# The product that spreads the routing weights over the experts' rows, contracted over 128 rows in place of 16

### What does this kernel compute?

```python
# flat: the 1024 tokens after layernorm, 256 wide; 8 experts of inner width 176, top 2
g = flat @ shared_gate.T
u = flat @ shared_up.T
shared_out = jax.nn.sigmoid(g) * u @ shared_down.T
weights = jax.nn.softmax(flat @ router_w.T, axis=-1)
top_w, top_idx = jax.lax.top_k(weights, TOPK)
comb = jnp.zeros_like(weights).at[jnp.arange(N)[:, None], top_idx].add(top_w)
ge = jnp.einsum('nh,eih->nei', xb, wg)      # bf16
ue = jnp.einsum('nh,eih->nei', xb, wu)
he = jax.nn.sigmoid(ge) * ue
de = jnp.einsum('nei,ehi->neh', he, wd)
routed = (comb.astype(jnp.bfloat16)[:, :, None] * de).astype(jnp.float32).sum(axis=1)
return x + shared_out.reshape(Bs, Ss, Hs) + routed.reshape(Bs, Ss, Hs)
```

### Which lines change?

`spread` and `combt` get 128 partitions in place of 16. The constant matrix has zeros in rows 16 to 127, and `combt` is set to zero on GpSimd early in the cross attention (128 x 512 float32 words); ScalarE writes only its first 16 rows, after a wait for that. The 22 spread products contract over 128 rows. The load of `spread` from memory grows from 16 to 128 rows of 2,816 bytes.

```diff
-    spread = np.zeros((2 * NE, WT * P), np.float32)
+    spread = np.zeros((P, WT * P), np.float32)
     spread[owner, np.arange(WT * P)] = 1.0 / CSCALE
     spread[NE + owner, np.arange(WT * P)] = 1.0 / CSCALE
-    c["spread"] = spread.reshape(2 * NE, WT, P).astype(np.float16)
+    c["spread"] = spread.reshape(P, WT, P).astype(np.float16)
...
-        spread = fb("spread", [2 * NE, WT, P], F16)
+        spread = fb("spread", [P, WT, P], F16)
...
-        combt = fb("combt", [2 * NE, G, TOK], F16)
+        combt = fb("combt", [P, G, TOK], F16)
...
                     g.memset(vz[:, n, :, :, e::2, 2 * XD + e * XD:2 * XD + (e + 1) * XD].rearrange("p s r g c -> p (s r) g c"), 1.0).then_inc(late_set, 1)
+            g.memset(combt[:].rearrange("p g n -> p (g n)").bitcast(F32), 0.0).then_inc(late_set, 1)
             widen(0)
...
                 act.wait_ge(comb_psum, gr + 1)
-                s.activation(combt[:, gr], lbank[gr].bitcast(F16)[0:2 * NE, 0:TOK], ACT.Copy).then_inc(comb_rows, 1)
+                act.wait_ge(late_set, 7)
+                s.activation(combt[0:2 * NE, gr], lbank[gr].bitcast(F16)[0:2 * NE, 0:TOK], ACT.Copy).then_inc(comb_rows, 1)
```

### What does the profiler show before the change?

The page is one execution under the profiler, slowest core; times in us unless marked ns, Lnnn a source line. Parts: engine busy times, 40 slices in busy tenths (PEclk is TensorE's granted clock), DMA queues, the critical chain, the costliest instruction groups (busy, mean ns, idle before and its releaser), DMA issues. The chain is left out here.

```text
span 912.7 us, 22004 instructions
## 1 busy us (share of the span) xinstructions
PE 826.9 (91%) x7421; PEld 532.5 (58%) x7458; DVE 720.9 (79%) x1227; ACT 615.2 (67%) x1020; POOL 537.3 (59%) x689
## 2 busy tenths in 40 slices
PE   3777999999999999999999999997989999988997
PEld 1344777667766777676766777675645333323353
DVE  8588887888888888888888888885545888872746
ACT  3566888788877888788778888785332277765522
POOL 6447669687696886967869669667302134321300
PEclk9798999999999999999999999998978999976999
DMA  5302010110100101101011010000000160000000
GB/s 144 112 1 82 2 36 6 32 36 0 34 25 9 34 0 34 34 0 34 0 34 34 0 34 0 12 3 1 2 1 0 28 108 22 20 21 15 11 23 24
DMA packets 34416, 23.98 MB, mean 26 GB/s; under 512 B 5062, under 2 KB 33414, under 8 KB 34235
## 3 DMA queue, kind: packets, MB, share of 16 engines
q1 hardware_dynamic: 31643, 19.00, 7.3%
q0 software_dynamic: 2720, 4.29, 2.3%
HBM read 22.68 MB, written 1.05 MB: 26 GB/s over the span
## 5 line engine op out<-in xcount | busy, mean ns | idle before, releaser
L1025 DVE SCALAR_TENSOR_TENSOR y<-psum,cwh,y 128x508 f32<-128x508 f32 (+2 forms) x384 | 281.7, 740 | 24.0 <-ACT y L701 18.0
L491 POOL TENSOR_TENSOR ct<-lm,levels 128x256 f16<-128x256 f32 x224 | 151.6, 698 | 12.0 <-DVE lm L1048 12.0
L477 POOL TENSOR_TENSOR sql<-sq,sqh 128x1024 f16<-128x1024 f32 x32 | 68.3, 2135 | 120.2 <-ACT sq L748 120.2
L701 ACT ACTIVATE y<-psum,cwh 128x512 f32<-128x512 f32 x128 | 99.3, 776 | 49.9 <-PE psum L1312 49.9
L1341 PE MATMUL psum<-wo,vt 128*128 128x256 f32 x512 | 126.0, 389 | 1.2 <-DVE y L1025 1.2
L1341 PEld LDWEIGHTS psum<-wo,vt 128*128 128x128 f32 x512 | 92.3, 190 | 11.9 <-DVE y L1025 2.0
L1164 DVE TENSOR_REDUCE mx<-psum 128x4 f32<-128x1024 f32 x64 | 77.7, 1221 | 13.4 <-PE psum L1630 13.1
L1005 DVE TENSOR_TENSOR ux<-ux,psum 128x512 f16<-128x512 f16 x64 | 43.9, 686 | 55.2 <-PE psum L1425 54.0
L822 ACT ACTIVATE et<-psum 128x1024 f32<-128x1024 f32 x64 | 65.4, 1022 | 32.0 <-PE psum L1651 31.0
L1312 PE MATMUL psum<-xth,whi 128*128 128x512 f16 x256 | 80.3, 397 | 7.2 <-POOL wlo L458 2.9
L1312 PE MATMUL psum<-xtl,whi 128*128 128x512 f16 x256 | 79.5, 393 | 0.0
(11 more groups left out here) (215 smaller groups left out, 1953.2 us busy)
## 6 DMA issues: line engine op xcount, KB each, us to landing
wraw<-in_L_attn_Wv SPq DMA_DIRECT2D x32, 128.0 KB, 2.9
wo<-in_L_attn_Wo SPq DMA_DIRECT2D x16, 256.0 KB, 2.8
wraw<-in_L_attn_Wk SPq DMA_DIRECT2D x16, 128.0 KB, 2.6
wraw<-in_L_attn_Wq SPq DMA_DIRECT2D x16, 128.0 KB, 2.9
moved<-avs SPq DMA_DIRECT2D x128, 16.0 KB, 1.8
x<-in_x SPq DMA_DIRECT2D x8, 128.0 KB, 4.0
maskrow<-in_mask_row POOLq DMA_DIRECT2D x1, 1024.0 KB, 5.3
xt<-in_ctx SPq DMA_DIRECT2D x1, 1024.0 KB, 6.0
```

Source lines behind the costliest of these rows:

```text
L477: g.tensor_tensor(lo, f, hi, ALU.subtract).then_inc(sq_split, 1)
L491: g.tensor_tensor(dst, src, pick.unsqueeze(1).to_broadcast([P, NB, T // (2 * m), m]), ALU.mult).then_inc(masked[l], 1)
L701: s.activation(y[:, n], ubank[n % 2].rearrange("p (j t) -> p j t", j=NB), ACT.Identity, scale=cwh[:, (a.c // 2) % 2, n, TAPS - 1:TAPS], bi ...
L1025: v.scalar_tensor_tensor(out=y[:, n, :, sh:], in0=u[:, :, 0:T - sh], scalar=cwh[:, (a.c // 2) % 2, n, TAPS - 1 - sh:TAPS - sh], in1=y[:, n ...
```

### How long did it take before?

| | |
|---|---|
| Time, median of 3 runs | 912.83 us (912.39 to 914.94) |
| Span of the profiled execution | 912.7 us |
| TensorE matmul (PE) busy | 826.9 us, 91% |
| VectorE (DVE) busy | 720.9 us, 79% |
| ScalarE (ACT) busy | 615.2 us, 67% |
| GpSimd (POOL) busy | 537.3 us, 59% |

### Did it help?

The kernel needs nearly the same time, 0.41% less.

The kernel after takes 910.72 us as the median of ten runs (906.45 to 914.02), against 913.03 us for the kernel before in ten runs on the same chip (912.39 to 914.94). The medians differ by 2.31 us, a ratio of 0.9975. The ratio estimated over all runs is 0.9959, with a 95% interval of 0.994 to 0.9979, which holds both. The profiled execution has a span of 908.6 us, against 912.7 us.

A forecast was written before the change was run, and what follows sets the result against it. TensorE was taken to pace the second group's steps, ScalarE and VectorE mostly the first's. Savings of 2.1 us there and at most 0.4 us here summed to 2.1 to 2.5 us, giving 910.5 us, range 909.2 to 912.7.

The forecast's parts named there:

- The reading of the idle times: Second group: a weight load can't run ahead beside a matmul of another row count; 128 rows everywhere hide both, 0.21 us a step.
- the author's estimate: Ahead of the row-count runs: 64 rows 1.72 us a step and 913.0 us, 96 rows 1.51 us and 910.7 us.
- The matmul doesn't lengthen with rows: Spread product on TensorE: the matmul itself keeps its 512 columns and should not lengthen.
- The first group of 512 tokens: Experts' stage, mostly bound by ScalarE and VectorE: about two steps with the spread product on the chain, 0.4 us at most.
- The second group: Experts' steps paced by TensorE: step from 1.72 to about 1.51 us, ten spread products on the path, 2.1 us.
- The middle of the sum: Total saving over both groups of steps, put at 2.1 to 2.5 us less.
- The side parts: Memset where GpSimd idles 6.2 us, matrix load ending far ahead of use; at worst, memset delays cross attention 0.5 us: 913.4 us.

### Why was the prediction right, and where its sum was off?

- **The main cause, shown.** The product that spreads the routing weights (the spread product) contracted over 16 rows, and stood in each step between products of 128 rows. The kernel became faster because TensorE no longer changes between the two twice in each of the steps that it paces. Each such change cost about 0.11 us, as the next weight load did not run ahead. With 128 rows the spread product adds 0.22 us to the chain of waits in place of 0.32, and the down product after it 0.44 in place of 0.54; a step fell from 1.72 to 1.52 us. With the same larger tensors, zeroing and wait, but only 16 rows read, the step was 1.72 us again and the kernel took 912.84 us against 913.6 us of the kernel before beside it; with 64 rows it was 1.72 us too (913.57 us), with 96 rows 1.52 us (911.81 us). The steps decide here, not the times: for each of these three the interval of the ratio to the kernel before holds 1. Taken together, the 20 runs with 16 or 64 rows read have a mean of 913.3 us and the 20 with 96 or 128 rows one of 911.0 us. The difference of 2.3 us (95% interval, by resampling the runs, about 0.9 to 3.6) fits the traces, though the ten runs with 128 rows were made at another time.
- **The reading of the idle times.** The prediction took 0.42 and 0.23 us of idle time ahead of two weight loads, which waited for no other engine, as loads that can't run ahead past a change in the number of rows. That held for 16 rows between 128: both are gone in the trace of the kernel after. It was worded too widely: 88 rows ahead of 128 cost nothing (0.43 us for the two spread products behind them), and neither did 96 rows between 128 (0.22 us for the spread product, 0.44 us for the down product), while 64 rows between 128 cost as much as 16 (0.32 and 0.54 us). What counts in these runs is on which side of a border between 64 and 88 rows the two products lie. That 64 rows would go with 16, and 96 with 128, was the author's estimate ahead of the runs; the steps bear it out, and why the border lies there no trace shows. How much of each 0.11 us is the load and how much a wait in front of it, no trace here separates. Between products that all use 128 rows the loads hide fully: four gate and up matmuls of 512 columns pass in 0.86 us, 0.215 us each.
- **The matmul doesn't lengthen with rows.** The prediction said so, and it held: 379 ns at 128 rows, 384 at 16. The load takes 98 ns in place of 90 and is hidden.
- **The first group of 512 tokens, 11 of the 22 steps.** At most 0.4 us was expected from two steps on the chain, of which part might be lost to the next wait. The stretch from the first expert sigmoid to the first shared product went from 20.56 to 20.15 us, 0.41 us, so nothing was lost. The rest of that group is paced by ScalarE and VectorE, and gives nothing: from 841.12 to 850.56 us, for one, the chain of the kernel after holds no piece of TensorE. The 0.41 us is one pair of executions; with 96 rows the stretch took 20.49 us, but TensorE had a granted clock of 0.50 there until 841 us and of 0.56 in the microsecond after, where the kernel after had 0.91 from 840 us and 1.00 from 841 us, so it isn't a second measurement of the same.
- **The second group: the term that was mis-sized.** The sum counted ten spread products in full, 2.1 us. The trace gives 1.86 us, which is nine. Eight steps have the spread and the down product on the chain, at 0.207 us each. The first two spread products stand side by side, so that one way in and one way out is saved for both (0.53 to 0.43 us, and 0.97 to 0.86 us in the gate matmuls behind them). The product of the last step is not on the chain, which goes over the sigmoid there. This term was 0.24 us too large. The middle of the sum, 2.3 us, took about 0.2 us for the first group, which gave 0.41. The two errors cancel, and that the sum came so close to the 2.27 us of the traces is in part luck.
- **The side parts.** The prediction put the zeroing and the longer load of the matrix at nothing. The zeroing took 0.52 us on GpSimd, and from the first product of the cross attention (703.4 us before, 702.1 us after) to the first expert sigmoid it was 139.5 and 139.0 us: it delays nothing that can be seen. The longer load was issued at 709.7 us, 130 us ahead of its first use.
- **The whole.** 910.5 us was predicted and 910.72 us measured. The two traces differ by 2.27 us in the experts' stage, 0.25% of 913 us, and the two medians by 2.31 us. The ratio over all runs, 0.9959, would be 3.7 us, and its interval, 0.994 to 0.9979, holds both. What is beyond 2.3 us isn't explained by the rows of the spread product. The forecast had given 0.58 to a change within 0.3% and 0.37 to a larger gain; the medians fall in the first and the ratio over all runs in the second, so the runs don't settle which came true. As a single kernel's runs spread over 7.6 us, a median within 0.22 us of the forecast is luck beyond what the sum can claim.
- **What moved ahead of the experts, open.** In six profiled executions the first expert sigmoid, which waits for no spread product, started between 840.2 us and 843.7 us. The four with the larger tensors, the zeroing, the wait and the longer load started it first (840.2 us with 16 rows read, 840.6 with 96, 840.9 with 64, 841.1 with 128), and the two without them last (842.9 us in the kernel before, 843.7 us with 16 rows in two halves). The zeroing, the wait and the longer load did not make that lead. It was there at the first product of the cross attention (700.7 to 702.1 us in the four, 703.4 and 705.8 us in the two), ahead of the zeroing (it began 705.2 to 706.6 us) and of the longer load (issued at 707.0 to 709.7 us). What is left is chance or something else in which the two programs differ; no run here tells these apart. The times speak for chance without deciding it: the 20 runs with the larger tensors and 16 or 64 rows read have a mean of 913.3 us, the 31 of the kernel before beside them 913.7 us, and the ratio with 16 rows read is 0.9985 (0.9956 to 1.0014).

### What carries over to other kernels?

Look in the timeline for weight loads that begin only when the matmul ahead has passed its columns, with an idle time that no other engine ends, and compare the row counts on both sides. Where a small product stands between products over 128 rows and TensorE sets the pace, pad it with zero rows. Here that cost no matmul time (379 ns in place of 384) and saved about 0.1 us on either side; 96 rows did as much as 128, and 64 did nothing. Where a product can't be padded, put small products side by side: two 16-row products in a row added 0.53 us and 0.11 us to what followed, where two apart add 0.32 us each and 0.11 us to what follows each. Count only the steps in which the product lies on the chain.

### What did the runs show of the hardware that was not expected?

- What costs is crossing a border, and not a difference of row counts: 88 rows ahead of 128 cost nothing (0.43 us for the two products behind them), nor did 96 rows between 128 (0.22 us for the product), and 64 rows cost as much as 16 (0.32 us).
- Two 16-row matmuls of 256 columns, with two loads, took the same 0.32 us on the chain as one of 512 columns with one load.
- The wander from one execution to the next is larger than the effect: 31 runs of the kernel before beside the experiments ranged from 909.26 to 921.17 us. The start of the cross attention's first product ranged from 700.7 us (96 rows) to 705.8 us (16 rows in two halves). The granted clock from 600 to 700 us, the last column but two of these rows, was 0.90 in the execution with 96 rows (first fence) and 0.83 in the one with two halves (second fence):

```profile
600.00:700.00 100.00, 86.00 (x664) 58.90 (x665) 59.14 (x113) 43.35 (x80) 37.63 (x46) 0.90 0.00 1
```

```profile
600.00:700.00 100.00, 86.75 (x641) 57.39 (x641) 54.94 (x105) 42.62 (x79) 37.52 (x45) 0.83 0.00 1
```

Taken microsecond by microsecond, the clock was 1.00 in 77 of the 100 and 0.50 in 19 with 96 rows, and 1.00 in 63 and 0.50 in 31 with two halves. So the lower value held for more of that stretch where the cross attention started later. How much of the 5.1 us comes from that is not shown. A difference of 2 us in the whole is therefore best read from the stage that the change reaches. From the first shared product to the last sigmoid the six executions took 42.4 us in the four with 16 or 64 rows, and 40.5 us in the two with 96 or 128.
